# Four GNN layers on one core: the first layer with its destination table in three bfloat16 parts, relations in one masked tile, attributes of eight tiles stacked, and set-up and node phase in one block

## The chip, the cores and the metric

The kernel runs on one core of a Trainium2 chip. The metric is the device time of one execution in microseconds, as the median of the runs of a kernel. An execution profiled by the hardware gives the start and length of every instruction and DMA of that core.

## What is computed

A graph of 3125 nodes with 64 features and 53125 edges, sorted by destination, goes through four layers. Each is `x = x + layer(relu(layernorm(x)))`. The change is in the first:

```python
edge_feat = jnp.concatenate([V[src], V[dst], one_hot(rel_ids, 8)], axis=-1)
h = jax.nn.relu(edge_feat @ W1 + b1)
msg = h @ W2 + b2
out = V + segment_sum(msg, dst, num_segments=V.shape[0])
```

The second layer is a graph attention with edge attributes of 16 numbers (`ea16`), the third a graph convolution, the fourth an equivariant attention. The first layer's loop over the edges also makes what the second wants of each edge: four attention logits of the edge's attributes (`edge_a`, the attributes times a 16x4 matrix `v16`) and whether the edge is a self loop.

## The kernel before, in words

The edges are cut into 416 tiles of 128, and four tiles make a group, so every edge loop has 104 groups. Since the edges are sorted by destination, the destinations of a tile lie in a window of 128 nodes from the tile's first one (`base_i`, loaded into registers by `bases_of`).

W1 is applied on nodes, not on edges. The node phase writes `TA` (source part) and `TB` (destination part) to DRAM, each a table of 3125 x 64 in float32. For each group of the edge loop then:

- POOL (GpSimd) gathers rows of `TA` by source, one indirect DMA of 128 rows a tile, into `ga` (L280). The ring holds 8 groups: before group g it waits until `pre` of group g-8 is done.
- SP loads the places of the edges in their windows (`dl`, L331), relations (`rel_i`, L421), attributes (`re`, L422), the four bases (L310), and the four windows of `TB` (`win`, L322), whose addresses come from registers.
- DVE makes the one-hot `one` of places for the sums (L339), its transpose `oneT` (L336), the one-hot of relations in 8 partitions (L497), adds `ga` to the products (`pre`, L488), and adds the sums of the group before last into `acc` (L480), four additions at register addresses, each waiting for the one before.
- PE multiplies in float32, for each tile, relations and attributes with `wre` (L462, 68 columns) and `oneT` with the window (L463, 64 columns), and later the messages with `one` (L449).
- ACT takes the relu and copies logits and self flags into `msg` and `edge_a` (L434 to L437).

Every engine has its own order of instructions, and semaphores tie them. On POOL all gathers are written out. On the other four engines the first 8 groups are written out and the other 96 are a hardware loop of 12 turns of 8 groups (`each_group`). An indirect DMA is the only work of POOL in the loop. Before the loop stand two blocks, the set-up and the node phase, each ended by a barrier of all engines.

The loops of the other layers have the same make: POOL gathers through a ring, SP loads, PE multiplies, DVE adds into `acc`. The second layer's loop (POOL L985, SP L1002 and L1008) is written out for all groups on all engines, has a gather ring of 24 groups, and its SP loads just `dl`, the bases and four windows a group, with a small load of `drow` each eighth group.

Of the kernel before, what the change touches and what calls it, by code (L numbers as in the profile page):

```python
# [23 lines left out]
F32 = mybir.dt.float32  # L24
BF16 = mybir.dt.bfloat16
# [5 lines left out]
N = 3125  # L31
# [12 lines left out]
REL = 8  # L44
EPS = 1e-5
# [47 lines left out]
def build(nc, A, out):  # L93
    with ExitStack() as ctx:
# [43 lines left out]
        edge_a = sb("edge_a", [128, NT, 4])  # L138
# [6 lines left out]
        self_e = sb("self_e", [128, NT])  # L145
# [3 lines left out]
        wre = sb("wre", [128, D + 4])  # L149
        b1r = sb("b1r", [REL, D])  # L150
# [6 lines left out]
        TB = dram("TB", [NW, D])  # L157
        DL = dram("DL", [1, EP], BF16)


        l_x, l_i, l_w0 = sem("l_x"), sem("l_i"), sem("l_w0")
        c_pool, c_dve, c_zero = sem("c_pool"), sem("c_dve"), sem("c_zero")
        l_zero, l_d, l_dl = sem("l_zero"), sem("l_d"), sem("l_dl")
        base_f = tmp("base_f", [128, NT])
        dr_i = tmp("dr_i", [NT // GT, GT, W], I32)
        dr_f = tmp("dr_f", [NT // GT, GT, W])
        dr_b = tmp("dr_b", [NT // GT, GT, W], BF16)
        with nc.Block() as block:
            @block.sync
            def _(sp):  # L170
                sp.dma_start(X[:], A["x"].rearrange("(p j) f -> p j f", p=PN)).then_inc(l_x, 16)
                sp.dma_start(dr_i[:], A["dst_rows"].rearrange("(p t) e -> p t e", t=GT)).then_inc(l_d, 16)
                sp.dma_start(src_i[:], A["src"]).then_inc(l_i, 16)
                sp.dma_start(dst_i[:], A["dst"]).then_inc(l_i, 16)
                sp.dma_start(base_i[:], A["dst"][0:1, :].partition_broadcast(128)).then_inc(l_i, 16)
                w1d = A["L0_gnn_W1"]
                sp.dma_start(w1[:], w1d[0:2 * D, :].rearrange("(a k) n -> k a n", a=2)).then_inc(l_w0, 16)
                sp.dma_start(b1r[:], A["L0_gnn_b1"].partition_broadcast(REL)).then_inc(l_w0, 16)
                sp.wait_ge(c_zero, 1)
                sp.dma_start(wre[0:REL, 0:D], w1d[2 * D:2 * D + REL, :]).then_inc(l_w0, 16)  # L180
                sp.dma_start(w2x[0:D, 0:D], A["L0_gnn_W2"]).then_inc(l_w0, 16)
                sp.dma_start(w2x[D:D + 1, 0:D], A["L0_gnn_b2"]).then_inc(l_w0, 16)
                sp.dma_start(wedge[:], A["L1_gnn_W_edge"].rearrange("k (h c) -> k h c", h=4)).then_inc(l_w0, 16)
                sp.dma_start(atte[:], A["L1_gnn_att_edge"].partition_broadcast(16)).then_inc(l_w0, 16)
                sp.wait_ge(c_dve, 2)
                sp.dma_start(TB[N:NW, :], zero[:, 0:D]).then_inc(l_zero, 16)
                sp.wait_ge(c_dve, 12)
                sp.dma_start(DL.rearrange("o (p f) -> (o p) f", p=NT // GT), dr_b[:].rearrange("p t e -> p (t e)")).then_inc(l_dl, 16)
                sp.dma_start(wre[REL:REL + 16, D:D + 4], v16[:]).then_inc(l_dl, 16)
                sp.wait_ge(l_dl, 32)  # L190
                sp.wait_ge(l_zero, 16)
                sp.wait_ge(l_x, 16)
                sp.wait_ge(l_i, 48)
                sp.wait_ge(l_w0, 7 * 16)

            @block.gpsimd
            def _(pool):
                pool.memset(w2x[:], 0.0).then_inc(c_pool, 1)
                pool.memset(wre[:], 0.0).then_inc(c_pool, 1)
                pool.memset(ident[:], 0.0).then_inc(c_pool, 1)  # L200
                pool.iota(iota_i[:], [[1, 128]], 0, 0).then_inc(c_pool, 1)
                pool.iota(iota_pi[:], [[0, 1]], 0, 1).then_inc(c_pool, 1)
                pool.wait_ge(c_pool, 5)
                pool.affine_select(out=ident[:], in_=ident[:], compare_op=ALU.not_equal, fill=1.0, base=0,
                                   pattern=[[-1, 128]], channel_multiplier=1).then_inc(c_pool, 1)

                pool.affine_select(out=w2x[:, D:D + 6], in_=w2x[:, D:D + 6], compare_op=ALU.not_equal, fill=1.0,
                                   base=-D, pattern=[[-1, 6]], channel_multiplier=1).then_inc(c_zero, 1)

            @block.vector  # L210
            def _(dve):
                c = Chain(dve, c_dve)
                c.mark(dve.memset(acc[:], 0.0))
                c.mark(dve.memset(zero[:], 0.0))
                dve.wait_ge(c_pool, 5)
                c.mark(dve.tensor_copy(iota_row[:], iota_i[:]))
                c.mark(dve.tensor_copy(iota_p[:], iota_pi[:]))
                dve.wait_ge(l_i, 48)
                c.mark(dve.tensor_copy(dloc[:], dst_i[:]))
                c.link(dve.tensor_copy(base_f[:], base_i[:]))  # L220
# [128 lines left out]
        with nc.Block() as block:  # L349
            @block.vector  # L350
            def _(dve):
                c = Chain(dve, n0_dve)
                ln_relu_steps(c, n0_var, n0_std, 1, XC=XC)

# [1790 lines left out]
```

## Time and profile before

| what | value |
|---|---|
| median of 3 runs | 4141.91 us (4127.03 to 4169.97) |
| the profiled execution, its own time | 4166.05 us |
| its span from first to last instruction | 4164.3 us |
| first layer's edge loop | 58.7 to 763.5 us |
| mean granted TensorE clock | 0.760 of full |

The span is the profile's time between the first and the last instruction; the execution's own time is 1.8 us more. Shares of busy time are means over stages with different limits, so the first layer is read by itself.

### The profile page before, as it was taken

Reading aid. Unit: us, or ns where it says so; the run is one execution under the profiler, and the core shown is the slowest. Engines: PE = TensorE matmul, PEld = TensorE weight load, DVE = VectorE, ACT = ScalarE, POOL = GpSimd, SP = SyncE. Lnnn points to the kernel's source line nnn. Section 1 sums busy time; section 2 is a strip of 40 time slices with the busy share of each in tenths; the row PEclk is TensorE's granted clock in tenths of the full one; section 3 lists DMA queues with packets and bytes.
Section 4 is the critical chain, followed back from the end, with each engine's and each line's share of the span. In section 5 each row is a group of like instructions: output and inputs, shape, how many; then the busy total and the mean of one; then the engine's idle time right before and its main releaser. Section 6 shows DMA issues by size and latency. Waiting matters only on the chain. (4 is left out here: it accounts for less than half of the span.)

```text
span 4164.3 us, 51407 instructions
## 1 busy us (share of the span) xinstructions
PE 2790.7 (67%) x14056; PEld 2335.0 (56%) x14056; DVE 2245.0 (54%) x4902; ACT 859.9 (21%) x2404; POOL 2060.8 (49%) x2122
## 2 busy tenths in 40 slices
PE   2577787504555557277667737878788788877886
PEld 2577777503544556155555625766667666665672
DVE  2444444505666676444444424666666566655666
ACT  0011101114444453011111001122212122212222
POOL 3666666174655530466666245445455444544430
PEclk7555555556777777588888867898889889988995
DMA  2233333122222220144444346666666566655550
GB/s 61 61 68 68 68 67 69 36 39 44 46 44 43 47 40 2 37 130 135 129 129 133 105 117 151 149 144 147 142 149 161 142 143 144 161 131 135 139 121 8
DMA packets 332848, 404.36 MB, mean 97 GB/s; under 512 B 171101, under 2 KB 202721, under 8 KB 332410
## 3 DMA queue, kind: packets, MB, share of 16 engines
q1 hardware_dynamic: 251124, 251.20, 26.5%
q0 software_dynamic: 66560, 96.41, 10.9%
q10 hardware_dynamic: 14976, 54.53, 3.5%
q8 instruction: 84, 1.38, 0.1%
q14 instruction: 104, 0.85, 0.1%
HBM read 339.81 MB, written 62.07 MB: 97 GB/s over the span
## 5 line engine op out<-in xcount | busy, mean ns | idle before, releaser
L1885 PE MATMUL psum<-ckv,z 128*128 128x256 f32 x4160 | 1076.8, 408 | 80.3 <-issue 78.4
L1885 PEld LDWEIGHTS psum<-ckv,z 128*128 128x128 f32 x4160 | 821.3, 205 | 223.2 <-issue 110.3
L1778 POOL DMA_INDIRECT acc<-QW,dst_i x416 | 393.2, 945 | 660.9 <-DVE vw L1947 552.4
L985 POOL DMA_INDIRECT ga<-T,src_i x416 | 420.7, 1011 | 307.7 <-PE psum L1088 148.2
L280 POOL DMA_INDIRECT ga<-TA,src_i x416 | 418.4, 1006 | 248.2 <-DVE pre L488 137.0
L280 POOL DMA_INDIRECT ga<-T,src_i x416 | 399.6, 961 | 246.0 <-issue 111.9
L1786 POOL DMA_INDIRECT ga<-XX,src_i x416 | 398.1, 957 | 153.3 <-issue 125.3
L1932 DVE TENSOR_TENSOR z<-psum,shb 128x2560 f32<-128x2560 f32 x104 | 293.5, 2822 | 210.2 <-DMA ga<-T,src_i 177.2
L462 PE MATMUL psum<-wre,re 128*128 128x68 f32 x832 | 254.0, 406 | 195.8 <-DMA win<-TB 137.5
L1976 DVE TENSOR_TENSOR acc<-acc,psum 128x256 f32 x416 | 175.4, 422 | 306.6 <-DMA ga<-T,src_i 240.3
L462 PEld LDWEIGHTS psum<-wre,re 128*128 128x128 f32 x832 | 210.4, 310 | 225.0 <-issue 150.8
L1079 PE MATMUL psum<-HT,wy 128*128 128x128 f32 x1664 | 286.7, 339 | 21.9 <-issue 11.4
L1079 PEld LDWEIGHTS psum<-HT,wy 128*128 128x128 f32 x1664 | 264.4, 247 | 29.0 <-issue 14.9
L1578 DVE TENSOR_TENSOR wkvo<-psum,b2kv 128x1024 f32<-128x1024 f32 x104 | 127.4, 1225 | 275.0 <-DMA ga<-T,src_i 169.5
L1545 PE MATMUL psum<-one,ga 128*128 128x128 f32 x832 | 138.6, 319 | 180.7 <-DVE one L339 113.8
L1331 DVE TENSOR_TENSOR acc<-acc,psum 128x256 f32 x416 | 175.5, 422 | 153.2 <-remote 69.3
L463 PE MATMUL psum<-win,oneT 128*128 128x64 f32 x832 | 246.3, 397 | 0.0
L1545 PEld LDWEIGHTS psum<-one,ga 128*128 128x128 f32 x832 | 125.3, 224 | 206.2 <-issue 147.8
L1529 PEld LDWEIGHTS psum<-w2kv,hid 128*128 128x128 f32 x832 | 177.0, 213 | 105.1 <-issue 82.1
L1529 PE MATMUL psum<-w2kv,hid 128*128 128x256 f32 x832 | 217.6, 409 | 16.2 <-issue 15.7
L480 DVE TENSOR_TENSOR acc<-acc,psum 70x128 f32 x416 | 117.8, 283 | 192.0 <-remote 82.4
L463 PEld LDWEIGHTS psum<-win,oneT 128*128 128x128 f32 x832 | 212.7, 313 | 0.0
(337 smaller groups left out, 4148.1 us busy)
## 6 DMA issues: line engine op xcount, KB each, us to landing
shb<-in_ea SPq DMA_DIRECT2D x104, 640.0 KB
WKV<-wkvo ACTq DMA_DIRECT2D x104, 512.0 KB
shb<-in_ea SPq DMA_DIRECT2D x104, 512.0 KB
wkv<-WKV SPq DMA_DIRECT2D x104, 512.0 KB
dl<-DL SPq DMA_DIRECT2D x208, 128.0 KB
win<-TB SPq DMA_DIRECT2D x416, 32.0 KB
ga<-T,src_i POOLq DMA_INDIRECT x832
ef<-in_ea SPq DMA_DIRECT2D x104, 128.0 KB
```

The source lines that it names most:

```text
L280: pool.indirect_dma_start(o, None, table, bass.IndirectOffsetOnAxis(ap=src_i[:, g * GT + t:g * GT + t + 1], axis=0)).then_inc(s_g[k], 16)
L462: pe.matmul(P[:, o:o + D + 4], re[:, k % ER, t * W:(t + 1) * W], wre[:], start=True, stop=False)
L463: last = pe.matmul(P[:, o:o + D], oneT[:, k % 2, t * 128:(t + 1) * 128], win[:, k * GT + t, 0:D], start=False, stop=True)
L985: pool.indirect_dma_start(ga[:, ring(g) + t, :], None, T1, bass.IndirectOffsetOnAxis(ap=src_i[:, g * GT + t:g * GT + t + 1], axis=0)).then ...
L1079: last = pe.matmul(sums_of(n)[:, a * 128:(a + 1) * 128], wy[:, g % YR, t, 2 * a:2 * a + 2, :].rearrange("p h f -> p (h f)"), one[:, g % OR ...
L1331: dve.tensor_tensor(a, a, sums_of(g * GT + t).rearrange("p (a n) -> p a n", a=2), ALU.add).then_inc(e1_acc, 1)
L1529: last = pe.matmul(kvp(k)[:, t * 256:(t + 1) * 256], hid[:, k % 2, t * 128:(t + 1) * 128], w2kv[:], start=True, stop=True)
L1545: last = pe.matmul(bank[k % 2][:, t * 128:(t + 1) * 128], ga[:, pair:pair + 2, :].rearrange("p a f -> p (a f)"), one[:, k * GT + t, :], st ...
L1778: pool.indirect_dma_start(qg[:, (g % QR) * GT + t, :], None, QW, bass.IndirectOffsetOnAxis(ap=dst_i[:, g * GT + t:g * GT + t + 1], axis=0) ...
L1786: pool.indirect_dma_start(ga[:, (g % GR) * GT + t, :], None, XX, bass.IndirectOffsetOnAxis(ap=src_i[:, g * GT + t:g * GT + t + 1], axis=0) ...
L1885: last = pe.matmul(kv_of(k)[:, t, :], z[:, k % 2, j, t * 128:(t + 1) * 128], ckv[:, j, :], start=(j == 0), stop=(j == NZ - 1))
L1932: dve.tensor_tensor(z[:, k % 2], bank[0][:].unsqueeze(1).to_broadcast([128, NZ, GT * W]), shb[:, k % 2], ALU.mult).then_inc(e3_z, 1)
```

## The change

1. Set-up and node phase are one block with one barrier at its end. The relations (`rel_i`, 16 loads) and all edge attributes (`ea`, one load) are loaded there by ACT's queue, and stay in SBUF for the whole loop. The mask `relT` of all edges is made there in one instruction.
2. `TB` becomes a table of three bfloat16 parts side by side, high, middle and low, whose sum is the float32 value: 3 x 64 columns, 384 bytes a row in place of 256.
3. PE's edge products take bfloat16: for two tiles one product of the relations (`relT` against `wrel`, 384 columns, the mask in `wrel` picks the tile), for each tile one of `oneT` and the window (192 columns). The attributes are stacked, 16 numbers of eight tiles in 128 partitions, and one float32 product of 32 columns serves two groups. The sums stay float32.
4. DVE adds the three parts with a reduction over PSUM (L585), and no longer makes the one-hot of relations in the loop.
5. SP's part of a group is one load of places, the bases and four windows.
6. The loop is written out for all 104 groups on all engines, its steps lie further apart (DVE makes the transpose a group ahead and adds the parts two groups behind), the gather ring has 16 groups, products have three buffers and messages three.

The core of the diff (line numbers in the text above are those of the kernel before, from here on also those of the kernel after):

```diff
-        TB = dram("TB", [NW, D])
+        TB = dram("TB", [NW, 3 * D], BF16)
...
+            def _(act):
+                act.wait_ge(l_x, 16)
+                for b in range(RB):
+                    act.dma_start(rel_i[b * REL:(b + 1) * REL, :], A["rel"][b:b + 1, :].partition_broadcast(REL)).then_inc(l_rel, 16)
+                act.dma_start(ea[:], A["ea16"].rearrange("p (n e) -> p n e", e=W)).then_inc(l_ea, 16)
                 ln_std_step(act, n0_var, n0_std, 1)
...
-                gather_program(ga, pool, TA, D, e0_g, e0_pre)
+                for g in range(G):
+                    if g >= RG:
+                        pool.wait_ge(e0_pre, g - RG + 1)
+                    for t in range(GT):
+                        pool.indirect_dma_start(ga[:, g % RG, t, :], None, TA, bass.IndirectOffsetOnAxis(
+                            ap=src_i[:, g * GT + t:g * GT + t + 1], axis=0)).then_inc(e0_g[g % RG], 16)
...
-                    place_load(dl, sp, i, k, e0_dl, e0_oT, e0_sp)
-                    sp.dma_start(rel_i[:, k % ER, :], A["rel"][:, cols].partition_broadcast(REL)).then_inc(e0_e[k % ER], 16)
-                    sp.dma_start(re[REL:REL + 16, k % ER, :], A["ea16"][:, cols]).then_inc(e0_e[k % ER], 16)
-                    window_loads(win, sp, i, k, TB, D, e0_w, e0_P, e0_sp)
+                    sp.dma_start(dl[:, g % DR, :], DL[:, g * GT * W:(g + 1) * GT * W].partition_broadcast(128))\
+                      .then_inc(e0_dl[g % DR], 16)
+                    starts = bases_of(sp, g // UG, g % UG)
+                    if g >= UG:
+                        sp.wait_ge(e0_P, g - UG + 1)
+                    for t in range(GT):
+                        sp.dma_start(win[:, g % UG * GT + t, :], TB[bass.ds(starts[t], W), :]).then_inc(e0_w[g % UG], 16)
...
-                        pe.matmul(P[:, o:o + D + 4], re[:, k % ER, t * W:(t + 1) * W], wre[:], start=True, stop=False)
-                        last = pe.matmul(P[:, o:o + D], oneT[:, k % 2, t * 128:(t + 1) * 128], win[:, k * GT + t, 0:D],
-                                         start=False, stop=True)
+                        pe.matmul(P_of(g)[:, t:t + 2, 0:3 * D], relT[:, n // RB * W:(n // RB + 1) * W], wrel[:, n % RB:n % RB + 2, :],
+                                  start=True, stop=False)
+                        for u in (t, t + 1):
+                            last = pe.matmul(P_of(g)[:, u, 0:3 * D], oneT[:, g % DR, u * W:(u + 1) * W], win[:, g % UG * GT + u, :],
+                                             start=False, stop=u == t + 1)
+                    if g % 2 == 0:
+                        last = pe.matmul(edges_of(g), ea[:, g // 2, :], vblk[:].rearrange("p t h -> p (t h)"), start=True, stop=True)
...
+                    dve.tensor_reduce(add[:, g % 2], P_of(g)[:, :, 0:3 * D].rearrange("p t (q f) -> p t f q", q=3),
+                                      AX.X, ALU.add).then_inc(e0_add, 1)
...
+                for x in range(G + 4):
+                    if x + 1 < G:
+                        places(x + 1)
+                    if 0 <= x - 2 < G:
+                        parts_added(x - 2)
+                        one_hots(x - 2)
+                    if x >= 4:
+                        starts = bases_of(dve, (x - 4) // UG, (x - 4) % UG)
+                    if 0 <= x - 2 < G:
+                        with_gathered(x - 2)
+                    if x >= 4:
+                        add_sums(x - 4, starts)
```

SP in the edge loop, one group, before (ISA and REGISTER_ALU are register work for an address):

```order
L421 REGISTER_ALU [waits e0_P,e0_rel]
L421 DMA rel_i<-in_rel 8x512
L422 DMA re<-in_ea 16x512
L310 ISA
L310 TENSOR_LOAD base_i
L53 REGISTER_ALU
L322 ISA [waits e0_P]
L322 DMA win<-TB 128x64
```

and after:

```order
L506 DMA dl<-DL 128x512 [waits e0_oT]
L234 TENSOR_LOAD base_i
L512 ISA [waits e0_P]
L512 DMA win<-TB 128x192
L512 ISA
```

Two of the seven DMAs of a group and four register steps went, and the three other pairs of window load and register step, not shown, follow in both.

POOL at the start of the edge loop, before:

```order
L409 MEMSET re 128x2048
L410 MEMSET msg 128x8
L280 DMA ga<-TA,src_i 128x64 x32
L280 DMA ga<-TA,src_i 128x64 [waits e0_pre]
L280 DMA ga<-TA,src_i 128x64 x3
```

and after:

```order
L491 UNCONDITIONAL_BRANCH [waits barrier_Pool_Activation_PE_DVE_SP_gather]
L493 MEMSET msg 128x12
L498 DMA ga<-TA,src_i 128x64 x64
L498 DMA ga<-TA,src_i 128x64 [waits e0_pre]
L498 DMA ga<-TA,src_i 128x64 x3
```

The first gather that waits is the 65th, not the 33rd.

DVE, one group of the loop, before:

```order
L339 TENSOR_TENSOR one<-iota_row,dloc 128x512
L336 TENSOR_SCALAR oneT<-dl,iota_p 128x512
L497 TENSOR_SCALAR re<-rel_i,iota_p 8x512
L310 ISA
L310 TENSOR_LOAD base_i
```

and after:

```order
L571 TENSOR_SCALAR oneT<-dl,iota_p 128x512
L585 TENSOR_REDUCE add<-psum 128x256
L576 TENSOR_TENSOR one<-iota_row,dloc 128x512
L234 TENSOR_LOAD base_i
L593 TENSOR_TENSOR pre<-ga,add 128x256
L601 ISA
```

The comparison of relations is gone, the reduction over three parts is new, and `oneT` is made first.

## Rows read from the trace of the kernel before

**Rows 1.** The page, first part: busy time and share of the span by engine.

```profile
PE 2790.7 (67%) x14056; PEld 2335.0 (56%) x14056; DVE 2245.0 (54%) x4902; ACT 859.9 (21%) x2404; POOL 2060.8 (49%) x2122
```

**Rows 2.** First edge loop by stretch: busy by engine, PEclk, DMA, GB/s.

```profile
76.00:118.00 42.00, 8.55 (x35) 6.74 (x34) 0.78 (x3) 0.25 (x1) 29.52 (x32) 0.50 0.23 42
118.00:700.00 582.00, 445.51 (x2139) 421.05 (x2139) 271.38 (x720) 58.69 (x360) 360.04 (x357) 0.56 0.33 68
700.00:765.00 65.00, 50.08 (x286) 47.44 (x285) 35.97 (x98) 7.86 (x48) 15.28 (x15) 0.68 0.25 55
```

**Rows 3.** POOL's gathers: two of the timeline, then their group, 118 to 724 us.

```profile
114.02 0.94 POOL L280 DMA_INDIRECT ga<-TA,src_i  x1 [0.30 <-issue]
122.09 0.94 POOL L280 DMA_INDIRECT ga<-TA,src_i  x1 [7.12 <-DVE pre L488]
...
L280 POOL DMA_INDIRECT ga<-TA,src_i x371 | 374.4, 1009 | 234.7 <-DVE pre L488 137.0 <-issue 97.7
```

**Rows 4.** SP's timeline, loads of places alone, one a group: start, length.

```profile
58.70 0.37 SPq L331 DMA_DIRECT2D dl<-DL  x1
...
81.90 1.41 SPq L331 DMA_DIRECT2D dl<-DL  x1
...
103.64 0.70 SPq L331 DMA_DIRECT2D dl<-DL  x1
...
734.21 0.33 SPq L331 DMA_DIRECT2D dl<-DL  x1
...
738.62 0.33 SPq L331 DMA_DIRECT2D dl<-DL  x1
```

**Rows 5.** The same of the second layer's loop, at its start and later.

```profile
825.82 0.42 SPq L1002 DMA_DIRECT2D dl<-DL  x1
...
829.00 0.35 SPq L1002 DMA_DIRECT2D dl<-DL  x1
...
874.28 0.70 SPq L1002 DMA_DIRECT2D dl<-DL  x1
...
893.88 0.70 SPq L1002 DMA_DIRECT2D dl<-DL  x1
```

**Rows 6.** Loops of layers two (two stretches) and three, as Rows 2.

```profile
840.00:945.00 105.00, 1.57 (x24) 1.15 (x24) 3.07 (x9) 8.65 (x12) 79.39 (x85) 0.50 0.23 37
...
1100.00:1200.00 100.00, 55.28 (x412) 48.72 (x411) 69.17 (x181) 47.46 (x106) 58.97 (x59) 0.76 0.27 44
...
1765.00:2328.00 563.00, 398.39 (x1664) 296.46 (x1664) 266.00 (x556) 63.89 (x93) 356.47 (x372) 0.86 0.42 130
```

**Rows 7.** DVE's groups in the edge loop from 118 to 724 us.

```profile
L480 DVE TENSOR_TENSOR acc<-acc,psum 70x128 f32 x376 | 106.5, 283 | 181.0 <-remote 82.4 <-PE psum L449 44.7 <-issue 16.4
L339 DVE TENSOR_TENSOR one<-iota_row,dloc 128x512 f32<-128x512 f32 x94 | 65.1, 692 | 3.4 <-issue 3.3
L336 DVE TENSOR_SCALAR oneT<-dl,iota_p 128x512 f32<-128x512 bf16 x94 | 47.2, 502 | 52.3 <-DMA dl<-DL 44.2 <-issue 8.1
L497 DVE TENSOR_SCALAR re<-rel_i,iota_p 8x512 f32<-8x512 int32 x94 | 45.0, 479 | 2.4 <-DMA re<-in_ea 2.2
L488 DVE TENSOR_TENSOR pre<-ga,psum 128x256 f32<-128x256 f32 x93 | 39.0, 420 | 105.7 <-PE psum L463 54.8 <-remote 34.3 <-issue 15.9
```

**Rows 8.** Prices of kin instructions, grouped by line and shape over the whole span.

```profile
L1175 DVE TENSOR_REDUCE lgt<-psum 128x128 f32<-128x384 f32 x26 | 14.3, 551 | 98.4 <-issue 98.4
...
L1066 PE MATMUL psum<-win,oneT 128*128 128x24 bf16 x416 | 30.3, 180 | 233.8 <-issue 115.1 <-DMA win<-T1W 80.6 <-ACT oneT L1021 22.2
L1529 PE MATMUL psum<-w2kv,hid 128*128 128x256 f32 x832 | 217.6, 409 | 16.2 <-issue 15.7 <-ACT hid L1558 0.5
```

**Rows 9.** Timeline of set-up and node phase: start, length of one.

```profile
19.19 1.82 DVE L241 TENSOR_REDUCE st<-X 125x25 f32<-125x1600 f32 x1 [2.05 <-PEq L168]
...
27.65 1.83 DVE L249 TENSOR_TENSOR H<-n_XC,st 125x1600 f32<-125x1600 f32 x1
...
42.85 0.33 SPq L382 DMA_DIRECT2D TB<-n_tab  x1
```

More of the change, by code:

```diff
@@ L44 @@
 REL = 8
+RB = 128 // REL
 EPS = 1e-5
@@ L365, in _, with middle @@
+                def middle(r):
+                    j0, n = R0[r]
+                    act.wait_ge(n0_rest, r + 1)
+                    act.activation(tb[:, j0:j0 + n, 1, :], XC[:, j0:j0 + n, :], ACT.Copy).then_inc(n0_mid, 1)
+                for r in range(len(R0)):
+                    high(r)
+                    if r:
+                        middle(r - 1)
+                middle(len(R0) - 1)
+                act.wait_ge(l_ea, 16)
             @block.tensor
@@ L376, in _ @@
                     last.then_inc(n0_m, 1)
[L378 to L388 removed]
+                pe.wait_ge(c_set, 8)
@@ L389, in build @@
+                pe.wait_ge(c_wr, 3)
+                pe.matmul(bank[4][:, 0:D + 1], rep8[:].rearrange("k b r -> k (b r)"), wc[:], start=True, stop=True)
+                pe.matmul(bank[4][:, 128:132], rep16[:].rearrange("k t r -> k (t r)"), v16[:], start=True, stop=True).then_inc(c_rep, 1)
+        first.close()
+        G = NT // GT
+        RG = 16
+        MR = 3
+        OR = 4
+        MS = D + 6
+        e0_g = [sem(f"e0_g{k}") for k in range(RG)]
         e0_w = [sem(f"e0_w{k}") for k in range(UG)]
-        ER = 4
@@ L391, in build @@
[L391 removed]
         e0_dl = [sem(f"e0_dl{k}") for k in range(DR)]
[L393 to L398 removed]
+        e0_one, e0_oT, e0_P, e0_add, e0_pre, e0_ed, e0_ms, e0_S, e0_acc, e0_ones = [sem("e0_" + x) for x in
+            ("one", "oT", "P", "add", "pre", "ed", "ms", "S", "acc", "ones")]
@@ L468, in _, with places @@
-                each_group(pe, body)
-                sums(NI - 1, UG - 2)
-                sums(NI - 1, UG - 1)
+                for x in range(G + 3):
+                    if x < G:
+                        products(x)
+                    if x >= 3:
+                        sums(x - 3)
             @block.vector
             def _(dve):
-                def add_sums(i, k, starts):
-                    g = i * UG + k
+                def places(g):
+                    dve.wait_ge(e0_dl[g % DR], (g // DR + 1) * 16)
+                    if g >= DR:
+                        dve.wait_ge(e0_P, g - DR + 1)
+                    dve.tensor_scalar(oneT[:, g % DR, :], dl[:, g % DR, :], iota_p[:, 0:1], None, ALU.is_equal).then_inc(e0_oT, 1)
```

375 lines of the change are left out of this document (207 added, 168 removed).

## The prediction

> **What bounds the kernel now.** I read the shares of the engines first [rows 1]: none is near full, so the first layer has to be read by stretches. Its edge loop runs from the first load of places at 58.7 us [rows 4] to some 765 us [rows 2] (the next layer step begins at 763.5), 705 us, and has two regimes.
>
> The regime of most of it is the stretch 118 to 700 us [rows 2]. POOL issues 357 gathers there, 89.25 groups in 582 us, so a group takes T = 6.52 us. Of these PE is busy 445.5/89.25 = 5.0 us, at a granted clock of 0.56, most of it the lower level of 1.2 GHz. DVE is busy 3.0 us, and by kinds 0.69 + 0.50 + 0.48 + 0.42 + 4 x 0.28 = 3.2 us [rows 7]. POOL's gathers take 1.01 us and the 0.30 us behind each [rows 3] make at the least 4 x 1.25 = 5.0 us a group (0.95 us in the undisturbed row), and 5.3 us as the group of rows has it with what disturbs it; the rest it waits for `pre`. PE's long waits end with a window's landing. So SP must be looked at, whose queue is in no busy count. After POOL has issued its last gather (724 us), SP's loads of places follow each other at 738.62 - 734.21 = 4.41 us [rows 4]: that is SP's own price of a group in the hardware loop. Beside POOL the same program takes 6.52 us. SP therefore sets the rate, and POOL's gathers cost it 6.52 - 4.41 = 2.11 us a group.
>
> The other regime is what POOL does to everybody when it never has to wait. At the start its ring lets 32 gathers go at once, and with the groups that finish meanwhile the run lasts from 58.7 to 114.0 us; the next gather is at 122.1 us [rows 3]. From 76 to 118 us PE is busy 8.6 us of 42, DVE 0.8, ACT 0.3 [rows 2], and SP's loads of places at 81.90 and 103.64 us are 21.7 us apart [rows 4]. The second layer, with SP's program of the kind that the change brings, shows the same for longer: from 840 to 945 us POOL issues 85 gathers without a wait, PE is busy 1.6 us of 105 [rows 6], and SP's groups are 893.88 - 874.28 = 19.6 us apart, after 829.00 - 825.82 = 3.18 us at the start, when the run was young [rows 5].
>
> **The change part by part.**
>
> *Set-up.* The layernorm starts at 19.19 us, behind a barrier that waits for small DVE steps and loads [rows 9]; in one block it waits for x and a few short steps. I have no row for x alone: the gain lies between 0 and 14 us, and I take 10. The new copies to `TB` write 1.2 MB where 0.8 MB were, after a stretch from 42.85 us [rows 9] to 58.7 us [rows 4] that was writes and barrier: +3 us. DVE's mask and weights, 3328 and 3072 elements, are priced by the 1600 in 1.83 us of [rows 9] and the 512 in 0.48 us of [rows 7] at 3.1 + 3.5 us, with a few small ones 9 us; they lie beside that write of some 12 us, and would cost 9 if it were gone. ACT's 17 DMA issues at about 0.37 us [rows 4] are 6.3 us, ahead of a square root which is wanted 8 us after the layernorm's start (before 27.65, [rows 9]): covered, 0 to 3 us if not. Together the loop starts at 51 us, between 45 and 60.
>
> *SP.* Two DMAs and the loop's register work go. Its own price is then that of the second layer's young run, 3.18 us [rows 5], down from 4.41. With the same 2.11 us lost to POOL a group takes 5.29 us.
>
> *POOL.* Nothing changes in a gather: floor 5.0 us. So where SP's wait goes, POOL is next.
>
> *PE.* Eight float32 products with two records each become six bfloat16 ones. No row has their shape: not under the 0.18 us of a 24-column one, not over the 0.41 us that 256 columns take in float32, counted double for the 384-column ones [rows 8]. That is 1.1 to 3.3 us, with the sums and half an attribute product about 2 us more, 3.1 to 5.3; I take 3.7, since the most of the six have 192 columns. Under 5.0: it no longer counts.
>
> *DVE.* Out 0.48, in a reduction of 768 numbers a lane from PSUM. The one of 384 takes 0.55 [rows 8]: 0.8 (a third as a fixed part) to 1.1 (all in proportion), I take 0.95. The comparison for `oneT` now writes bfloat16: 0.2 to 0.5, taken at 0.5. `pre` adds in SBUF, at most the 0.42 of [rows 7]. Sum 3.2 - 0.48 + 0.95 = 3.7 us, 4.0 with the gaps at register steps, still under 5.0; three waits more stand ahead of its additions, but two groups later than before, so that less is waited for.
>
> *ACT.* Four instructions become two and a half; it is idle nine tenths.
>
> *The ring of 16 groups.* 64 gathers go at once instead of 32. In such a run a group takes about 20 us once the run is older than some 15 us [rows 4, 5]. If 6 groups finish in it, POOL issues 16 + 6 = 22 groups in 22 x 5.0 = 110 us. (The second layer's SP began 6 to 7 groups in such a time.) So the run ends at 51 + 110 = 161 us with 6 groups done; before, 122 us found 5 done, and at 161 us it was 11. This part loses 5 to 6 groups, some 33 us. At the other end it gives something back: POOL is done 16 groups ahead, not 8, and the last 16 go at 4.1 us (SP 3.2, DVE 4.0).
>
> *Sum.* I take T = 5.5 us, between the 5.29 above and the third layer's loop, 563 us for 372 gathers, 6.05 us a group [rows 6], whose SP has still less to do and which still doesn't come down to 5.0: nearer to SP's own number, as it is of this loop. After the run 98 groups are left: 82 x 5.5 = 451, 16 x 4.1 = 66, and 5 us of pipeline. The loop ends at 161 + 451 + 66 + 5 = 683 us, not 764: -81 us. Of the profiled execution's 4166 us that leaves 4085, and the median of the runs, 4142, is 24 less: **4061 us**. The other layers read `edge_a` with a step of 5 in place of 4: nothing that I can price.
>
> A rule of the Trainium skill speaks on the starved run. The trace has PE, ACT and SP all but standing while POOL gathers without a pause [rows 2, 6]. The Trainium skill, SBUF — State Buffer, section Who interferes with whom, holds that only the port pair of VectorE and GpSimd contends and that PE and ACT wait for nobody; by that the run would cost them nothing. What that would give is the fourth rival below; the trace does not agree.
>
> **The rivals.**
>
> *A, forecast:* T between 5.3 and 5.7. 4045 to 4078.
>
> *B, POOL alone bounds:* SP, PE and DVE all fit under 5.0, and waits of POOL vanish. 82 x 5.0 = 410, the end 642 us, -122: 4020. For it: each is priced under 5.0 by itself. Against: no loop of this trace holds 5.0 for long, and a POOL that never waits starves the rest [rows 6].
>
> *C, as the third layer:* T = 6.05. 82 x 6.05 = 496, end 728, -36: 4106. For it: that loop's PE and DVE loads are near those here.
>
> *D, no starved run at all:* 104 x 5.0 = 520 from 51 us and 12 of pipeline, end 583, -181: 3961. Against it stand [rows 2, 5, 6]; for it only the rule above.
>
> *E, SP was not it:* the 2.11 us are not tied to SP's number of instructions, or the waits move to DVE or to semaphores, and T stays 6.5. 82 x 6.5 = 533, end 765: 0, so 4142. The second layer's loop, with the new SP program and a ring of 24, issues 59 gathers in 100 us [rows 6], 6.8 us a group; its DVE does more (69 us of 100), which speaks against taking it over.
>
> *F, slower:* the longer lead makes unthrottled runs come back in the middle of the loop. With 16 groups of ring a run can last 40 us after any stall of the others, and passes two groups at 20 us instead of 7 at 5.5. One such run costs some 28 us, and from the third on the 81 us are gone; at four +31, and 5 us for a late start: 4142 + 36 = 4178, and with T at 6.05 as well two runs are enough for slower than before. Against: before, with 8 groups of ring, no second run like the first is seen in 582 us, since each finished group frees only four gathers, and that is so in a ring of any size.
>
> **How the numbers follow.** Chances: A 0.46, B 0.17, C 0.16, D 0.04, E 0.11, F 0.06. The predicted time is A's. The range leaves out D and F, and reaches from B with 10 us for a shorter opening run to near E with the set-up's gain kept: 4010 to 4138. A measurement of this kernel can tell about 1%, 41 us: faster means under 4100. That is A, B, D and a few hundredths of C, 0.70; within it most of C, E and a part of F, 0.25; slower 0.05.
>
> **What would show it.** In the profile after: an opening run of gathers of about 110 us, with PE nearly idle through its later part; then gathers at 4 in 5.5 us with short waits for `pre`; SP's loads of places 3.2 us apart where POOL has ended, 4.1 if DVE holds them; PE busy under 4 us a group; the reduction at about 0.95 us; the loop's start near 51 us and its end near 683. I am wrong if SP's loss to POOL grows as its own work shrinks, if the run at the start passes more or fewer than 6 groups, or if the later layers move by more than 10 us.

## The result and the profile after

The changed kernel takes 4158.09 us (median of 42 runs, 4136.96 to 4206.32) where the kernel before takes 4136.66 (42 runs, 4103.68 to 4169.97). The ratio is 1.0058, 95% interval 1.0044 to 1.0073: slower by 0.6%. The forecast was 4061 us, faster by 2%. The profiled execution of after lasted 4164.12 us, with a span of 4162.4; it was 6 us above its median, that of before 29 us.

In the profiles the loss is in the first layer. Its edge loop starts at 61.70 us, the last gather is issued at 721.61, and the next layer step begins at 778.52. Before, the loop started at 58.7 us and that step at 763.5 us. The second layer's loop begins at 840.33 instead of 825.82 [rows 5]. So the layer is 15 us longer, although PE and SP have less to do in it and DVE only 0.3 us a group more (3.5 against 3.2 by kinds). The rest of the execution, from the start of the second layer's loop to the end of the span, took 3322 us where before took 3338. This is one execution each, and too rough to place 16 us: in four variants of the changed kernel that differ in the first layer alone and ran on one chip, the rest took 3292 to 3318 us. The windows of after, columns as in [rows 2]:

```profile
76.00:118.00 42.00, 6.68 (x30) 5.23 (x30) 6.82 (x14) 1.66 (x7) 31.64 (x35) 0.54 0.23 44
118.00:700.00 582.00, 221.63 (x1236) 168.59 (x1236) 257.79 (x653) 47.59 (x205) 363.64 (x360) 0.66 0.33 69
700.00:779.00 79.00, 43.09 (x274) 33.32 (x275) 62.41 (x162) 10.86 (x47) 12.84 (x13) 0.82 0.27 57
```

From 118 to 700 us PE's busy time fell from 445.5 to 221.6 us, yet POOL issued 360 gathers where it had issued 357: 6.47 us a group, as before. The costs that the forecast put on DVE are there (one kind of instruction to a row, from 118 to 721 us):

```profile
L601 DVE TENSOR_TENSOR acc<-acc,psum 70x128 f32 x345 | 97.7, 283 | 320.7 <-remote 283.4 <-issue 2.2 <-DVE acc L601 1.4
L585 DVE TENSOR_REDUCE add<-psum 128x256 f32<-128x768 f32 x87 | 82.4, 947 | 0.1
L576 DVE TENSOR_TENSOR one<-iota_row,dloc 128x512 f32<-128x512 f32 x87 | 59.1, 679 | 0.0
L593 DVE TENSOR_TENSOR pre<-ga,add 128x256 f32<-128x256 f32 x87 | 36.2, 416 | 0.0
L571 DVE TENSOR_SCALAR oneT<-dl,iota_p 128x512 bf16<-128x512 bf16 x87 | 30.0, 345 | 8.3 <-DMA dl<-DL 8.3
```

The first row names the new wait: DVE stands 320.7 us ahead of the additions of a group's sums, which wait for PE's products. PE in turn waits for those additions:

```profile
L555 PE MATMUL psum<-one,msg 128*70 128x128 f32 x696 | 128.3, 345 | 281.1 <-DVE acc L601 209.5 <-issue 71.5
```

A count is the value of a semaphore, by which one engine tells another how far it is. DVE and PE wait for each other's counts most of the time, and are busy 44% and 38% of it, so the time goes between them. Where it goes is seen in the timeline. POOL's gathers first (start, length, idle time before):

```profile
411.55 0.94 POOL L498 DMA_INDIRECT ga<-TA,src_i  x1 [6.95 <-DVE pre L593]
412.79 1.01 POOL L498 DMA_INDIRECT ga<-TA,src_i  x1 [0.30 <-issue]
...
437.01 0.94 POOL L498 DMA_INDIRECT ga<-TA,src_i  x1 [0.30 <-issue]
444.39 0.94 POOL L498 DMA_INDIRECT ga<-TA,src_i  x1 [6.44 <-DVE pre L593]
```

It is a cycle: 20 gathers without a pause from 411.55 to 437.01 us, then none until 444.39, so 5 groups in 32.8 us, 6.57 us each. The cycle repeats nearly through the whole loop. The other engines before and around the stop:

```profile
419.89 1.06 PE L555 MATMUL psum<-one,msg 128*70 128x128 f32 x8 [1.46 <-DVE acc L601]
...
424.67 8.59 SPq L512 DMA_DIRECT2D win<-TB  x4
424.81 1.53 DVE L601 TENSOR_TENSOR acc<-acc,psum 70x128 f32 x4 [3.01 <-remote]
...
426.48 1.95 PE L555 MATMUL psum<-one,msg 128*70 128x128 f32 x8 [4.38 <-issue]
...
435.39 5.34 SPq L512 DMA_DIRECT2D win<-TB  x4
...
437.01 0.94 POOL L498 DMA_INDIRECT ga<-TA,src_i  x1 [0.30 <-issue]
440.53 1.53 DVE L601 TENSOR_TENSOR acc<-acc,psum 70x128 f32 x4 [12.13 <-remote]
...
442.21 1.95 PE L555 MATMUL psum<-one,msg 128*70 128x128 f32 x8 [10.01 <-DVE acc L601]
...
443.20 1.88 SPq L512 DMA_DIRECT2D win<-TB  x4
...
444.16 0.42 ACT L526 ACTIVATE msg<-pre 128x256 f32<-128x256 f32 x1 [15.20 <-PE psum L555]
```

DVE had waited 12.1 us, PE 10.0 and ACT 15.2, and all go on between 2.6 and 6.2 us after POOL's last gather has ended (437.95). Then a group takes 3.5 us for as long as the next run is young. SP's four window loads take 1.88 us there, and 8.59 and 5.34 under the old run.

The order of the program says which count came late. PE may make the sums of a group only when DVE has added those of the group two before. So the products at 442.21, which follow the additions at 440.53, are two groups ahead of them, those at 426.48 one group, and those at 419.89 are the products that DVE adds at 440.53. They end at 420.95 us; DVE was ready for them at 428.4 and got their count at 440.5, 19.6 us after their end. The other way there is no such delay: PE's products start within 0.2 us of DVE's additions (442.06 to 442.21). From 200 to 600 us DVE waited 19 times more than 2 us for this one count, 168 us together, while PE and ACT went on within 0.1 us of what they need from DVE. PE, ACT and POOL stand because DVE stands.

The loading of the written-out loop's instructions can be left out here: the instruction queues carried 26 packets from 200 to 600 us (2 in the kernel before), but none of them lies between 421 and 442 us.

The opening and the start of the loop (SP's queue and the table writes):

```profile
36.84 0.26 SPq L327 DMA_DIRECT2D TA<-n_ta  x1
38.01 0.27 SPq L330 DMA_DIRECT2D TB<-n_tb  x1
61.70 0.35 SPq L506 DMA_DIRECT2D dl<-DL  x1
...
92.86 12.59 SPq L512 DMA_DIRECT2D win<-TB  x4
...
112.45 13.30 SPq L512 DMA_DIRECT2D win<-TB  x4
...
724.83 0.43 SPq L506 DMA_DIRECT2D dl<-DL  x1
...
727.71 0.42 SPq L506 DMA_DIRECT2D dl<-DL  x1
```

The layernorm began at 10.91 us (19.19 before), and `TB` was sent off at 38.01 us instead of 42.85 [rows 9]. But the loop began only 23.7 us later, where before it took 15.9. In the opening run POOL issued 80 gathers, to 161.98 us; SP began a group each 19.6 us in it. After the end of all gathers SP alone takes 727.71 - 724.83 = 2.88 us a group, and the tail of 16 groups runs at 3.5 us, which is DVE's own sum of the five rows above (0.35 + 0.95 + 0.68 + 0.42 + 4 x 0.28 = 3.5).

### The profile page after: what moved, and what is told of

Same layout as the page of the kernel before. It is cut to its first block and busy times, and to the rows that moved or that the text cites. A ratio compares the mean times of both kernels' runs of the same rounds, so it can differ in the third digit from the quotient of the medians.

```text
span 4162.4 us, 47011 instructions
## 1 busy us (share of the span) xinstructions
PE 2545.3 (61%) x13124; PEld 2052.7 (49%) x13124; DVE 2266.6 (54%) x4931; ACT 855.1 (21%) x2262; POOL 2056.1 (49%) x2122
## 5 line engine op out<-in xcount | busy, mean ns | idle before, releaser
L1992 PE MATMUL psum<-ckv,z 128*128 128x256 f32 x4160 | 1065.2, 404 | 95.3 <-issue 93.4
L1992 PEld LDWEIGHTS psum<-ckv,z 128*128 128x128 f32 x4160 | 811.5, 202 | 239.1 <-issue 131.3
L555 PE MATMUL psum<-one,msg 128*70 128x128 f32 x832 | 151.7, 342 | 301.5 <-DVE acc L601 229.8
L555 PEld LDWEIGHTS psum<-one,msg 128*70 128x70 f32 x832 | 123.8, 184 | 329.0 <-issue 284.1
L1973 PE MATMUL psum<-one,edge_a 128*128 128x128 f32 x832 | 171.6, 316 | 69.0 <-DVE edge_a L2066 57.4
L1973 PEld LDWEIGHTS psum<-one,edge_a 128*128 128x128 f32 x832 | 151.9, 210 | 100.1 <-DVE edge_a L2066 69.3
```

What stands on the lines that cost most here:

```text
L555: last = pe.matmul(S_of(g)[0:MS, t * 128:(t + 1) * 128], msg[:, g % MR, t, :], one[:, g % OR * GT + t, :], start=True, stop=True)
L1973: pe.matmul(sums_of(half)[:, o:o + 128], M3[:, k % 2, t, :], one[:, k % OR * GT + t, :], start=True, stop=True)
L1992: last = pe.matmul(kv_of(k)[:, t, :], z[:, k % 2, j, t * 128:(t + 1) * 128], ckv[:, j, :], start=(j == 0), stop=(j == NZ - 1))
```

## The experiments

After the result I had this theory, S: a run of gathers without a pause, once it is some 12 us old, holds back what the other engines need (SP's queue, counts between engines). Work taken from these engines then only lengthens their waits. Its rivals are that SP's work still sets the rate, that the ring sets it, and that a busy POOL as such does.

A ratio is to the kernel before on the same chip, with its 95% interval. After itself was not run again on those chips; its nearest kin, the late load of attributes below, has 1.0064 on one of them. The time of a group is the 400 us from 200 to 600, times four, divided by the number of gathers in them: 247 in after, 6.48 us.

**Ring of 8 or 4 groups.** The edit, and the same with 4:

```diff
-        RG = 16
+        RG = 8
```

> The changed kernel with the first loop's ring of gathered rows 8 groups deep where it has 16; nothing else. In the changed kernel POOL runs and stops in a cycle of 32.7 us to 5 groups (20 gathers in 25.5 us, then a gap of 7.4 us), 6.54 us a group. Theory S (a run of back-to-back gathers, once it is old, holds up the records of SP and the semaphores of the others, so a longer ring only makes longer runs): with half the lead the runs are shorter and the others get their turn sooner; opening run 48 gathers or fewer in place of 80, and a group takes 5.3 to 6.0 us, so the first loop ends 50 to 110 us earlier, 4050 to 4110 us. Rival R (the time of a group is what SP, PE and DVE need beside a POOL that gathers at all, whatever the lead): 6.5 us a group again, only the opening is a little dearer or cheaper, 4145 to 4175 us. Rival Q (the ring of 8 throttles POOL, which then waits for DVE each time): 6.8 us a group or more, over 4175 us.

> The changed kernel with the first loop's ring 4 groups deep where it has 16; nothing else. Theory S: no run of gathers can be longer than 16 plus what DVE frees meanwhile, the opening run stops after some 20 gathers, and a group takes the 5.1 us of its four gathers plus a stop of under 1 us, 5.3 to 6.2 us; 4040 to 4130 us. Rival R: 6.5 us a group, 4145 to 4175 us. Rival Q (the lead is too short to cover the landing of a gather and DVE's lag of two groups): 7 us a group or more, over 4190 us.

Ring 8: 4128.02 us, 0.998 (0.995 to 1.0011), 247 gathers. Ring 4: 4124.53 us, 1.0001 (0.9975 to 1.0026), 251 gathers, 6.4 us a group. Each theory missed in part; of the rival R the time of a group held. Runs of 20 gathers with stops of 7 us come in a ring of 4 too, and the group's time does not depend on the ring; S in the form "a shorter lead makes shorter runs" has fallen, since groups that finish keep freeing gathers. What the ring sets is what is left when POOL is done. With 4 the last gather is at 724.97 us, 3 us later than with 16, and the second layer's loop begins at 798.80 us, 42 us earlier. In the ring of 4 a stop shows the same late count:

```profile
456.12 1.06 PE L555 MATMUL psum<-one,msg 128*70 128x128 f32 x8 [2.33 <-issue]
...
465.60 1.95 PE L555 MATMUL psum<-one,msg 128*70 128x128 f32 x8 [5.88 <-issue]
...
467.10 0.41 DVE L593 TENSOR_TENSOR pre<-ga,add 128x256 f32<-128x256 f32 x1
467.30 5.79 SPq L512 DMA_DIRECT2D win<-TB  x4
...
474.90 0.95 POOL L498 DMA_INDIRECT ga<-TA,src_i  x1 [0.30 <-issue]
478.24 0.70 DVE L601 TENSOR_TENSOR acc<-acc,psum 70x128 f32 x2 [10.72 <-remote]
```

By the first row PE's eight products of the group end at 457.18 us; those at 465.60 are already the next group's. DVE is ready for the count at 467.5, and gets it at 478.2, after 10.7 us of waiting, 21 us after the products' end and 2.4 us after the last gather has ended (475.85). From 469.1 us on no engine works but POOL, and SP until 473.1.

**Half of SyncE's work.**

```diff
-                    sp.dma_start(dl[:, g % DR, :], ...)
+                    if g < DR:
+                        sp.dma_start(dl[:, g % DR, :], ...)
...
-                    for t in range(GT):
+                    for t in range(GT if g < UG else 2):
                         sp.dma_start(win[:, g % UG * GT + t, :], ...)
```

> The changed kernel (ring of 16) with SyncE relieved in the first loop: the destination columns are loaded for the first 4 groups only and kept, and from the ninth group on only two of the four table windows of a group are loaded, so the kernel leaves out three of five loads a group and its first layer is not the reference's. It tests the step on which the forecast rests, that a group takes SyncE's own time plus what POOL takes from it. By that step SyncE needs some 1.6 us and the group goes to POOL's floor, 5.0 to 5.3 us: the first loop about 110 us shorter, some 4040 us. By theory S (old runs of gathers stop the releases of all engines, TensorE's too, so no engine's own work sets the time): 6.3 to 6.6 us a group, the cycle of 20 gathers and a 7 us gap stays, 4140 to 4165 us.

4070.77 us, 1.002 (0.9993 to 1.0048) of a before that took 4061.29 on that chip; 252 gathers, 6.35 us a group. SP's step of the forecast asked for some 4040 us on a chip at 4142, 0.975; S asked for 6.3 to 6.6 us a group and held. Its windows from 200 to 600 us, those of after first, then of this kernel:

```profile
200.00:600.00 400.00, 163.44 (x916) 124.22 (x916) 192.15 (x488) 35.48 (x153) 250.86 (x247) 0.67 0.34 73
```

```profile
200.00:600.00 400.00, 165.44 (x928) 128.06 (x929) 196.79 (x499) 36.02 (x155) 254.28 (x252) 0.68 0.18 37
```

DMA traffic halves, from 73 to 37 GB/s, and the rate moves by 2%. DVE still waits 182 us for the late count (176 in after). Neither SP nor the load of the DMA engines sets the rate in the changed kernel.

**A pause on POOL.** With the ring of 16, and then with other rings and sizes; this is the edit with a ring of 4, `idle` being 128x512 or larger:

```diff
                         pool.wait_ge(e0_pre, g - RG + 1)
+                        if g > RG:
+                            pool.wait_ge(e0_idle, g - RG)
+                        pool.memset(idle[:], 0.0).then_inc(e0_idle, 1)
```

In the first of them, ring 16 with 512, the memset stands ahead of the gathers of every group from the second on, not from the seventeenth on as its expectation has it.

> The changed kernel with its ring of 16, and from the seventeenth group on a memset of 128x512 on POOL after each group's four gathers (about 0.5 us by the memsets of 3253 columns in 2.81 us), which does nothing but break the run of gathers. POOL's own floor becomes 5.1 + 0.5 = 5.6 us a group. Theory S in the form that any break lets the others through: 5.6 to 6.1 us a group, 4060 to 4120 us, and no cycle of 20 gathers. Theory S2 (only a stop of some microseconds lets them through, since what has been queued must first drain): 6.5 to 6.7 us a group with the cycle still there, 4150 to 4190 us. Rival R (a group's time is SP's records plus POOL's time): about 6.5 us as well, but with no cycle. Rival Q (the memset simply adds to what bounds): 7.0 us a group, 4350 us.

> The changed kernel with a ring of 4 and, from the fifth group on, the memset of 128x512 on POOL ahead of each group's gathers. With the ring of 16 the memset brought a group from 6.54 to 6.18 us in the steady part, and the ring of 4 left 6.4 us a group but only 4 groups to finish after the last gather where 16 were left. If the two add: 6.1 us a group, the first layer ends 35 us ahead of the ring of 4 alone, 4085 to 4100 us. If the ring of 4 makes the stops by itself and the memset adds to them: 6.5 to 6.9 us, 4125 to 4165 us.

> The same with 128x1024 in the memset, about 0.95 us by the memset of 3253 columns in 2.81 us. POOL's floor is then 5.05 + 0.95 = 6.0 us. If the share of time in which POOL does not gather is what lets the others through: the group stays at that floor, 6.0 to 6.1 us, no stop of 7 us is left, 4080 to 4100 us. If the pause is dead time: 6.9 us or more, over 4160 us.

> The changed kernel with its ring of 16 kept and the pause of 128x1024 from the seventeenth group on. It parts the ring from the pause. If the pause alone frees the loop: about 6.0 us a group in the steady part, but the opening run of 80 gathers and the last 16 groups after the last gather stay, so the layer ends 40 to 50 us later than with the ring of 4 (0.985): 0.995 to 0.998. If the short ring was needed for it: stops stay and a group takes 6.2 us or more, 1.000 or above.

> The changed kernel with a ring of 4 and the pause of 128x1024 a group cut in four: a memset of 128x256 (0.31 us each by the set-up's memsets of that size) ahead of each of the four gathers, 1.2 us a group. If POOL's share of time is what counts, the group sits at POOL's own time, 6.1 to 6.3 us, without stops of over 4 us: 4010 to 4030 us on the chip where before took 4061 and the single pause 4002 (0.988 to 0.993 of before). If one unbroken pause of about a microsecond is what lets the others through, the stops come back and a group takes 6.5 us or more: 1.000 of before or above.

| kernel | median us | ratio (95%) | gathers 200 to 600 us, us a group | DVE's wait for the late count, us (longest) | second layer's loop |
|---|---|---|---|---|---|
| after | 4158.09 | 1.0058 (1.0044 to 1.0073) | 247, 6.48 | 176 (15.0) | 840.4 |
| ring 16, 512 | 4118.63 | 0.9976 (0.9949 to 1.0003) | 258, 6.20 | 137 (10.7), 25 more with no releaser | 817.0 |
| ring 4, 512 | 4028.64 | 0.9922 (0.9883 to 0.9962) | 266, 6.02 | 152 (18.2) | 765.8 |
| ring 4, 1024 | 4001.72 | 0.9854 (0.9815 to 0.9892) | 268, 5.97 | 0 | 753.3 |
| ring 16, 1024 | 4064.44 | 0.9811 (0.9768 to 0.9854) | 269, 5.95 | 121 (5.1) | 765.6 |
| ring 4, 4 x 256 | 4065.67 | 0.986 (0.9815 to 0.9905) | 266, 6.02 | 63 (6.6) | 765.5 |

The medians come from chips and hours on which before took 4061 to 4138 us; only the ratios compare. The fifth column sums DVE's waits ahead of the additions for a count whose sender the profile doesn't know (`remote`), in the same 400 us. Giving POOL a microsecond of useless work a group makes the changed kernel 2 to 2.5% faster. The windows and POOL's groups of ring 4 with 1024, 200 to 600 us:

```profile
200.00:600.00 400.00, 212.38 (x1002) 166.67 (x1002) 219.08 (x536) 37.99 (x167) 327.77 (x336) 0.59 0.35 77
```

```profile
L503 POOL DMA_INDIRECT ga<-TA,src_i x268 | 263.4, 983 | 72.2 <-issue 62.0 <-POOL idle L501 10.2
L501 POOL MEMSET idle<- 128x1024 f32 x68 | 65.9, 969 | 0.0
```

In those 400 us POOL does not wait for `pre` at all: it sits at its own 4 x (0.98 + 0.23) + 0.97 + 0.15 = 5.97 us, and the stops are gone (with 512 it still waits for `pre` seven times, up to 6.0 us). So the others, who need 3.5 us, now keep up with it. The late count itself is gone only in the ring of 4 with 1024. With 512, with four pieces and in the ring of 16 it still comes, and what has changed is that POOL rarely or never comes to a stop by it. Four short pauses (0.33 us each, 1.3 together, against 0.97 for the long one) leave a group at POOL's own time too, so one unbroken pause of a microsecond is not needed; that expectation fell and the other held. The ring of 16 with the pause came out better than I had expected (0.995): its opening and its tail cost 12 us by the traces, and its ratio and that of the ring of 4 overlap.

**The same hold on the kernel before.** First the memset of 512 alone, then at most 4 groups ahead and 1024 (the edit shown):

```diff
-                if g >= ring:
-                    pool.wait_ge(s_used, (g - ring + 1) * per)
+                if g >= lead:
+                    pool.wait_ge(s_used, g - lead + 1)
+                    if idle is not None:
...
+                        pool.memset(idle[:], 0.0).then_inc(s_idle, 1)
```

> The kernel before (ring of 8) with the same memset of 128x512 ahead of each group's gathers in its first loop, from the ninth group on. If its 6.5 us a group was SyncE's own 4.4 us plus POOL's share, as the forecast put it, the memset gives SyncE nothing it lacks (POOL already stood 1.5 us of each group): 6.4 to 6.6 us, the time of before within 0.3%. If old runs of gathers already set the pace there: 6.0 to 6.2 us a group, 30 to 50 us less than before.

> The kernel before with the two edits that took the changed one to 0.985 of before: POOL at most 4 groups ahead in the first loop (8 before) and a memset of 128x1024 ahead of each group's gathers, from the fifth group on. It tells what the change is worth once POOL is held back in both. If SyncE's five loads and three more of the relation rows still set the pace there, a group stays at 6.3 to 6.6 us and the time at 0.995 to 1.005 of before; the change is then worth 1.2 to 1.7% under the throttle. If before is freed as well, a group goes to 6.0 us and the time to 0.985 to 0.990, and the change is worth nothing either way.

4072.31 us, 1.0023 (1.0000 to 1.0046), and 4122.0 us, 0.9999 (0.9965 to 1.0033): no gain. In the second, 242 gathers, 6.61 us a group. Its windows, and what its engines waited for, 200 to 600 us (engine, line, releaser: us in total, times, longest):

```profile
200.00:600.00 400.00, 305.05 (x1455) 287.73 (x1455) 185.84 (x482) 39.38 (x240) 292.77 (x303) 0.55 0.31 67
```

```profile
PE psum L468 <- DMA win<-TB: 75.1, 31, 4.3
...
POOL idle L281 <- DVE pre L494: 42.0, 26, 1.9
```

```profile
PEld psum L555 <- issue: 189.6, 45, 13.1
DVE acc L601 <- remote: 176.4, 23, 15.0
...
POOL ga L498 <- DVE pre L593: 76.4, 12, 7.0
```

The last three rows are after's, same stretch. In before PE is busy 305 us of 400 and waits 75 more for windows that SP loads, in short waits. That loop has its own work as its bound, and POOL waits for it. After has long waits for counts, up to 15 us. (Before has some too: DVE's waits of this kind are 48 us in the same stretch, the longest 6.7.) With POOL held the same way in both, the change is worth 0.9854 against 0.9999, 1.5%; on one and the same chip it is 0.9846 (the pause with the late load, below) against 0.9999. That this is near the forecast's 2% is luck: the group then sits at POOL's 5.97 us with the pause in it, not at SP's 5.29. Whether it is PE's work or SP's that bounds before, these runs don't part.

**Gathers or a busy POOL.**

```diff
+                        if g >= RG:
...
+                            pool.memset(idle[:], 0.0).then_inc(e0_idle, 1)
+                            continue
                         pool.indirect_dma_start(ga[:, g % RG, t, :], ...)
```

> The changed kernel (ring of 16) in which, from the seventeenth group on, each gather of the first loop is replaced by a memset of 128x1400 on POOL, about 1.25 us, in the same place and with the same waits; it leaves out those gathers, so its first layer is not the reference's. It tells whether a busy POOL or its gathers hold the others up. If it is POOL being busy on the memory of the engines: 6.0 to 6.6 us a group with the same stops, 4080 to 4160 us. If it is what a gather does besides (its descriptors and transfers): POOL's own 5.1 us a group and no stop over 4 us, the loop 130 to 150 us shorter, 0.965 to 0.975 of before.

3995.79 us, 0.9651 (0.9598 to 0.9704). POOL's and DVE's rows of 200 to 500 us:

```profile
L504 POOL MEMSET idle<- 128x1400 f32 x224 | 284.8, 1271 | 16.3
```

```profile
L593 DVE TENSOR_REDUCE add<-psum 128x256 f32<-128x768 f32 x67 | 62.9, 938 | 0.0
L579 DVE TENSOR_SCALAR oneT<-dl,iota_p 128x512 bf16<-128x512 bf16 x67 | 57.3, 855 | 0.2 <-issue 0.2
L584 DVE TENSOR_TENSOR one<-iota_row,dloc 128x512 f32<-128x512 f32 x67 | 45.2, 674 | 0.0
```

POOL is busy 95% of the time and nobody is starved: 67 groups in 300 us, 4.5 us each (they use up the lead of the gathers before), and DVE has no wait for the late count. The only price is `oneT`, 855 ns where after has 345. So it is what a gather does besides occupying POOL. What of it, these runs don't part: the transfers and POOL's work of issuing them were taken out together.

**The start of the loop.**

```diff
                 sp.dma_start(TB[0:N, :]...)
...
+                sp.dma_start(ea[:, 0:8], ea_src[:, 0:8]).then_inc(l_ea, 16)
+                sp.dma_start(ea[:, 8:], ea_src[:, 8:]).then_inc(l_ea2, 16)
...
-                act.dma_start(ea[:], ...).then_inc(l_ea, 16)
```

> The changed kernel with the 3.4 MB load of the edge attributes behind the writes of both node tables on SP (a first slice of 8, then the rest), where it stood on ScalarE ahead of them; TensorE waits for the slices inside the loop. It tells why the first loop started at 61.7 us and not at 51. Theory L (the table writes queued behind this load): TA and TB land 10 to 14 us earlier and the first gather starts at 47 to 53 us; the loop itself is unchanged, so 4143 to 4150 us, the loop ending 8 to 14 us earlier, or less if the load is then in the way of the opening. Rival (the 16 relation loads or the node phase alone set the start): first gather at 59 us or later, 4155 to 4165 us.

4152.0 us, 1.0064 (1.0039 to 1.0088). The first gather is at 56.91 us instead of 62.47, the second layer's loop at 835.5 instead of 840.4. So 5.6 of the 11 us by which the start was missed are this load's, less than I had expected of it, and they are too small to be seen in the ratio. With the ring of 4 and the pause of 1024:

> Ring of 4, pause of 128x1024 a group, and the edge attributes loaded behind both table writes. The pause gave 0.985 of before; the later load started the loop 5.6 us earlier. With POOL bound by its own time in the loop an earlier start is kept whole: 0.984 of before, within 0.3%; if the late load delays the opening groups it is at 0.985 or above.

4058.58 us, 0.9846 (0.9805 to 0.9887), as with the load in its old place (0.9854).

**Two more sizes.** A pause of 768, and the third layer's loop held back as well (at most 4 groups ahead, a memset of 128x768):

> Ring of 4, late load of the edge attributes, and a pause of 128x768 where the best so far has 1024. A group took 6.01 us with 512 (floor 5.5, six stops over 4 us in 70 groups) and 5.97 with 1024 (floor 6.0, none). If 768 still prevents the stops, 5.8 us a group, 15 to 20 us less, 0.981 of before; if they come back, 6.0 us, 0.985.

> The kernel of the run before (ring of 4, pause, late load) with POOL held back in the third layer's loop too: at most 4 groups ahead where it was 8, and a memset of 128x768 (0.7 us) ahead of each group. That loop runs at 6.05 us a group in the kernel before. If old runs of gathers hold up its engines too, a group falls to POOL's 5.8 us, 25 us less, 0.978 of before. If TensorE's own work (3.9 us of a group) and the writes bound it, nothing changes, 0.984; if the lead of 4 is too short, 0.99 or above.

4075.13 us, 0.983 (0.9783 to 0.9877), 268 gathers; and 4065.53 us, 0.9859 (0.9816 to 0.9902). Neither differs from the kernel it was made from. Several kernels beat both of the two kernels compared; the best ratio among those that compute the same, 0.9811, is the ring of 16 with a pause of 1024, and its interval overlaps those of the others with such a pause.

## Why the prediction was wrong

**The step that failed** is SP's: "With the same 2.11 us lost to POOL a group takes 5.29 us", and with it "SP therefore sets the rate". SP's own price came down as forecast (3.18 forecast, 2.88 measured), and the group's time did not move (6.52 before, 5.5 forecast, 6.48 measured). The 2.11 us were read off one loop as a constant that POOL's gathers add to SP's work. They are no such constant: after half of SP's loads were taken away the group still took 6.35 us. In its place the runs showed a state that sets in when the engines have less to do than POOL. They finish groups faster, so POOL need not wait, its run gets old, and then PE's count of the finished sums reaches DVE up to 19.6 us late (168 us of waiting in 400). DVE stands, and all others behind it, until POOL has used up its ring. Before, SP and PE were slow enough to make POOL stop after every 4 to 12 gathers, mostly for 1.5 to 3 us (the 137 us that it waited for `pre` in [rows 3]); the changed loop lost that brake. That the lost brake is the cause is argued from the two traces and borne out by the pause, which puts a brake back; why a gather's run delays the count stays open.

**The rivals.** E had the time (T unchanged), F the mechanism, and I gave them 0.11 and 0.06. My ground against F was that each group which finishes frees only four gathers, whatever the ring. The ring of 4 shows that this doesn't keep a run short: 20 gathers come in a row in it. It also shows that the longer lead, which F blamed, is not what brings the runs back. F's price, 28 us for a run that comes back, was taken from the opening; the returning runs are shorter, and cost 32.8 us to 5 groups instead of 27.5. D, no starvation, has fallen by the opening run; the Trainium skill, SBUF — State Buffer, section Who interferes with whom, has VectorE and GpSimd alone in contention. That rule is borne out by the memsets (`oneT` 855 ns against 345; ACT's relu 418 in both, PE's products for the sums 355 against 348), and it does not cover the gathers. B fell too: POOL's floor of 5.0 us was kept inside a run of gathers and over no longer stretch.

**The opening run** was to take 110 us with 6 groups done; it took 100 us (62.5 to 162.0), and its 80 gathers mean 4 groups done beyond the ring of 16. A stop of 14.4 us came right behind, one group later. The run's end, 161 us, was right to a microsecond by luck: a start 11 us late and a run 10 us short.

**The tail** of 16 groups at 4.1 us took 3.5 us each. **The reduction** of 768 was put at 0.95 us and took 0.947. **`oneT`**: 0.5, took 0.35. **PE** was put at 3.7 us a group, and 163.44 us for 61.75 groups are 2.6. These sizes were right or too dear, and only the tail's shows in the time.

**The set-up** was to bring the loop's start to 51 us; it came at 61.70. The layernorm's gain of 8 us was there, and was lost again behind the loads of 5.1 MB (relations and attributes) which the new block puts ahead of the table writes. The forecast priced ACT's 17 issues, not what they move: 5.6 us of it is shown to be the edge attributes'; the rest was not tried.

**The sum**: 778.5 us for the loop's end, not 683. From the opening run's end to the end of the last gather POOL took 560 us for the 84 groups left, 6.67 each with the stop behind the run, where the sum has 82 at 5.5, 451 us: 109 too little. The tail and the end gave 15 back (56 us, not 71). The late start does not enter, since the opening run made up for it.

**The later layers** were not to move by more than 10 us. The profiles have 16 us between them, less than the 26 us by which the same rest differs from variant to variant, so this sign can't be read.

## What to carry to other kernels

A stall that an engine's gathers cause is not a constant to be added to another engine's work; it depends on how long they go on without a pause, and so on whether anybody makes POOL wait. When you take work from the engines that throttle a gathering POOL, hold POOL back by another means, or the gain may turn into waits between the others. A ring's depth is paid for at the end: what POOL is ahead, the others still have to do when it is done.

## What the runs showed of the hardware

- Gathers without a pause (0.95 us each, one per 1.25 us) delay PE's count to DVE: in after DVE stood up to 15.0 us for it, and got it up to 19.6 us after the products' end. They stretch SP's four loads from 1.88 to 5.3 and 8.6 us and in the opening to 13 us. Memsets that keep POOL 95% busy do neither. Counts from DVE to PE and ACT are not delayed (within 0.1 us in the same stretch).
- A pause of 0.97 us to four gathers all but ended the late counts in a ring of 4 (0, 3 and 21 us of waiting in the three kernels with this first loop, where the ring of 4 alone has 167). In a ring of 16 they still came, up to 5.1 us late for DVE, and POOL no longer stopped. One of 0.54 us leaves most of them (152 us of waiting against 167 without it, ring of 4).
- All go on 2 to 3 us after the last gather has ended. The matmuls' ends in a trace are modelled; but PE started the next products at 421.12 and 426.48 us, long before the count came at 440.5, so it is the count rather than the work that is late. Where the delay arises was not found; the DMA engines' load is not it, since it halves without effect (73 to 37 GB/s), nor in the stop shown the loading of instructions.
- In the third layer's loop, which POOL also gathers for, DVE has no wait of this kind, and holding POOL back brought nothing (0.9859 against 0.9846; 257 gathers against 267 from 1800 to 2200 us). That this loop is bound by its own work is argued, not shown.
